# End of a selective scan loop by blocks, its prelude rebuilt, and three channel halves gated by GpSimd

**Profile.** The page is one execution under the profiler, slowest core; times in us unless marked ns, Lnnn a source line. Parts: engine busy times, 40 slices in busy tenths (PEclk is TensorE's granted clock), DMA queues, the critical chain, the costliest instruction groups (busy, mean ns, idle before and its releaser), DMA issues.

```text
span 1344.3 us, 14496 instructions
## 1 busy us (share of the span) xinstructions
PE 1169.9 (87%) x4978; PEld 617.1 (46%) x4978; DVE 972.0 (72%) x1393; ACT 798.7 (59%) x1097; POOL 549.8 (41%) x291
## 2 busy tenths in 40 slices
PE   5677599999988798999658999999999999797888
PEld 1231144444433343444435666666566666432554
DVE  4557899999986435325668999999899999623353
ACT  4454666666645324222657888888888888534542
POOL 8000288888850655453002545445445454500000
PEclk8879599999998899999869999999999999998999
DMA  3000255555531211111000000000000000000000
GB/s 117 0 2 8 94 183 189 180 191 182 187 129 68 70 34 39 39 41 28 0 2 14 21 15 15 21 14 21 15 14 21 15 15 15 1 0 0 1 1 32
DMA packets 30825, 68.35 MB, mean 51 GB/s; under 512 B 6072, under 2 KB 11736, under 8 KB 30488
## 3 DMA queue, kind: packets, MB, share of 16 engines
q1 hardware_dynamic: 30752, 67.43, 15.4%
HBM read 65.18 MB, written 1.44 MB: 50 GB/s over the span
## 4 chain that ended last, share of the span: by engine, by line
DVE 38%; PE 38%; ACT 17%; issue 5%; POOL 1%; DMA 0%; DVEq 0%; POOLq 0%; SPq 0%; ACTq 0%
DVE work L585 10%; DVE work L1412 6%; DVE work L1431 5%; ACT ps L487 5%; PE ps L880 5%; PE ps L1066 4%; PE ps L896 3%; PE ps L888 3%; ACT work L1273 3%; DVE yd L1476 3%; ACT work L1268 3%; PE ps L1107 2%; DVE work L1479 2%; PE ps L1675 1%; PE ps L1575 1%
## 5 line engine op out<-in xcount | busy, mean ns | idle before, releaser
L1540 POOL TENSOR_TENSOR ssum<-ssum,rs 128x1024 f32<-128x1024 f32 x32 | 77.1, 2408 | 221.3 <-DVE work L1412 219.0
L585 DVE TENSOR_TENSOR_SCAN work<-ps,work 128x1024 f32<-128x1024 f32 x64 | 146.6, 2290 | 8.8
L605 POOL TENSOR_TENSOR work<-work 128x1024 f32<-128x1024 f32 x43 | 102.5, 2383 | 116.7 <-DVE work L585 116.7
L1412 DVE SCALAR_TENSOR_TENSOR work<-work,w_t 128x1024 f32<-128x1024 f32 x96 | 123.3, 1285 | 24.2 <-ACT work L1273 21.9
L870 POOL TENSOR_TENSOR work<-work,ssum 128x1024 f32<-128x1024 f32 x32 | 77.0, 2406 | 127.7 <-DVE work L955 79.3
L409 PE MATMUL ps<-work,ident 128*128 128x512 f32 x256 | 123.0, 604 | 2.5 <-POOL work L605 2.4
L955 DVE TENSOR_TENSOR work<-work,ps 128x512 f32<-128x512 f32 x64 | 43.9, 687 | 109.4 <-PE ps L888 109.2
L487 ACT ACTIVATE ps<-work,A 128x1024 f32<-128x1024 f32 x64 | 71.6, 1119 | 83.3 <-DVE work L585 81.8
L934 ACT ACTIVATE work<-ps 128x512 f32<-128x512 f32 x64 | 38.1, 597 | 131.2 <-PE ps L880 131.2
L1548 POOL TENSOR_TENSOR yd<-yd,work 128x896 f32<-128x896 f32 x32 | 67.1, 2096 | 69.7 <-DVE work L1479 69.7
L1455 DVE SCALAR_TENSOR_TENSOR work<-work,ps 128x64 f32<-128x64 f32 x384 | 79.3, 275 | 6.2
(11 more groups left out here) (342 smaller groups left out, 2604.4 us busy)
## 6 DMA issues: line engine op xcount, KB each, us to landing
work<-bc_rows SPq DMA_DIRECT2D x43, 512.0 KB, 3.6
yd<-bc_rows SPq DMA_DIRECT2D x21, 512.0 KB, 3.7
rs<-w_rows SPq DMA_DIRECT2D x32, 256.0 KB, 3.4
ssum<-share_rows SPq DMA_DIRECT2D x32, 256.0 KB, 3.0
w_t<-in_tile_w SPq DMA_DIRECT2D x32, 195.5 KB, 2.4
work<-in_w SPq DMA_DIRECT2D x1, 2048.0 KB, 8.0
shared<-in_f SPq DMA_DIRECT2D x3, 512.0 KB, 5.8
work<-in_x SPq DMA_DIRECT2D x4, 256.0 KB, 3.5
```

The lines of the kernel that those rows point to most:

```text
L585: dve.tensor_tensor_scan(h, flat_pair(DABANK), h, 0.0, ALU.mult, ALU.add).then_inc(m0["scan"], 1)
L605: pool.tensor_tensor(HS[u % 4], HS[u % 4], CB[u % 3], ALU.mult).then_inc(m0["state"], 1)
L1412: c = dve.scalar_tensor_tensor(HC[u], HP[:, tap:tap + SEQ], par(u, "taps", tap), HC[u], ALU.mult, ALU.add)
L1540: pool.tensor_tensor(ssum[:, b, :], ssum[:, b, :], rs[:, :, :].rearrange("p k t -> p (k t)"), ALU.add).then_inc(m2["ss"], 1)
```

**Starting point.**

| | before |
|---|---|
| median of three runs | 1351.88 us (1346.26 to 1352.38) |
| the profiled execution | 1346.07 us, span 1344.3 us |
| TensorE, weight loads beside it | 1169.9 us (87%), 617.1 us (46%) |
| VectorE | 972.0 us (72%) |
| ScalarE | 798.7 us (59%) |
| GpSimd | 549.8 us (41%) |
| chain that ended last | DVE 38%, PE 38%, ACT 17%, issue 5% |
| first drive of the scan loop | starts at 154.72 us |
| last scan of the loop | ends at 381.98 us |
| first routing operation of layer 1 (L960) | starts at 421.37 us |

**Reference program.**

```python
def _mamba(u, ...):                        # u = layernorm(quantized x), D_INNER 256, D_STATE 16
    xz = u @ in_proj_w.T
    xs, z = jnp.split(xz, 2, axis=-1)
    xs = silu(causal_conv4(xs) + conv_b)
    dt, Bm, Cm = jnp.split(xs @ x_proj_w.T, [64, 80], axis=-1)
    dt = softplus(dt @ dt_proj_w.T + dt_proj_b)
    A = -jnp.exp(A_log)
    def step(h, inp):                      # lax.scan over the 1,024 tokens
        dt_s, B_s, C_s, x_s = inp
        h = h * jnp.exp(dt_s[..., None] * A) + (dt_s * x_s)[..., None] * B_s[:, None, :]
        return h, einsum('bds,bs->bd', h, C_s)
    y = (ys + D_param * xs) * silu(z)
    return y @ out_proj_w.T
out = qx + _mamba(layernorm(qx), ...)      # qx: x scaled by 128 / its group's peak, clipped

# experts of layer 0: probs = softmax(logits, axis=1); the two best of 8 per token give ind and w_tok
h = relu(x w1[e] + b1[e]); h = relu(h w2[e] + b2[e]); y = relu(h w3[e] + b3[e])
v = einsum('ebso,bse->eo', y, w_tok)
gate = einsum('bse,eo->bso', ind, v)       # x = x + out * silu(gate) ends the layer
```

**Patch.**

- The routing of layer 0 moves from ahead of the second norm to VectorE's wait for the projection, and its turn by TensorE takes 2 transposes and two trips through memory, where it took 16. The peak of a block is taken as the block comes.
- The first tap of the convolution moves to ScalarE, which reads the projection in PSUM. Projections, steps and convolutions of the two batches are interleaved; softplus is one activation; the split of B and C keeps one part with VectorE and gives two to GpSimd. The first six half steps of the experts (AHEAD) run in this prelude.
- Three of the four channel halves are summed and gated by GpSimd in the loop, two operations each, with ScalarE scaling by D. Two blocks are projected in the loop. The last half is read straight from PSUM, half by half, and its blocks go on under the norm of layer 1.
- In layer 1 the side work (SOFT) starts 5 steps later, and the first gate and up products one block later.

The diff, cut to its core (long runs of lines that are taken out stand in the listing above):

```diff
-        HS = [half for n in (3, 2) for half in (slot(n)[:, 0:SEQ], slot(n)[:, SEQ:])]
-        CB = [slot(13)[:, 0:SEQ], slot(13)[:, SEQ:], YD[:, :]]
+        HS = [half for n in (2, 3) for half in (slot(n)[:, 0:SEQ], slot(n)[:, SEQ:])]
+        CB = [YD[:, :], slot(13)[:, 0:SEQ], slot(13)[:, SEQ:]]
+        AHEAD = 6
+        OUTP_BANK = (2, 3, 4, 5)
+        MIX_BANK = (1, 0, 4, 5)
...
-            pe.wait_ge(f0["rt_out"], 1)
...
+            f0_turn_pe(pe)
+            def project_x(k):
                 b, h = divmod(k, NB // BATCH)
-                pe.wait_ge(m0["act"], m0["xs"] + MI * (b + 1))
+                pe.wait_ge(m0["xs"], MI * (b + 1))
+                if k == 0:
+                    pe.wait_ge(f0["rt_out"], 1)
                 if k >= 2:
-                    pe.wait_ge(m0["act"], m0["xd_out"] + k - 1)
+                    pe.wait_ge(m0["xd_out"], k - 1)
                     pe.wait_ge(m0["c_out"], k - 1)
...
                 for m in range(MI):
...
+                    mm = pe.matmul(ps[0:DR + 2 * DS, k % 2, :], W["x_proj"][:, m * (DR + 2 * DS):(m + 1) * (DR + 2 * DS)],
+                                   XS[:, MI * b + m, h * BL:(h + 1) * BL], start=(m == 0), stop=(m == MI - 1))
+                mm.then_inc(m0["xd"], 1)
+            def project_dt(k):
+                pe.wait_ge(m0["xd_out"], k + 1)
+                if k == 0:
+                    pe.wait_ge(m0["dt_ones"], 1)
+                    pe.wait_ge(m0["act"], m0["evac"] + 2 * MI * NB)
+                if k >= 2:
+                    pe.wait_ge(m0["delta"], k - 1)
+                for m in range(MI):
+                    mm = pe.matmul(ps[:, 4 + MI * (k % 2) + m, :], W["dt_proj"][:, m * P:(m + 1) * P], blk(dt_low, k), start=True, stop=True)
+                mm.then_inc(m0["dtp"], 1)
+            pe.wait_ge(load["pooled"], 16 * len(POOLED))
+            for v in range(3):
+                f0_experts_pe(pe, v)
+            project_x(0)
+            f0_experts_pe(pe, 3)
+            project_x(1)
+            project_dt(0)
+            f0_experts_pe(pe, 4)
+            project_dt(1)
+            f0_experts_pe(pe, 5)
+            project_x(2)
+            project_x(3)
+            project_dt(2)
+            project_dt(3)
...
-            pe.wait_ge(m0["dve"], m0["bc"] + NB)
+            pe.wait_ge(m0["b_lo"], NB // BATCH)
+            pe.wait_ge(m0["c_out"], NB)
...
-                f0_experts_pe(pe, u)
+                f0_experts_pe(pe, u + AHEAD)
                 if u >= 1:
                     add_up(u - 1)
+                if u in (len(UNITS) - 4, len(UNITS) - 3):
+                    out_project(pe, u - (len(UNITS) - 4))
+            pe.wait_ge(m0["drive"], len(UNITS))
+            f0_vector_pe(pe)
+            f0_mix_pe(pe, 0)
+            f0_mix_pe(pe, 1)
+            f0_mix_pe(pe, 2)
+            f0_mix_pe(pe, 3)
             add_up(len(UNITS) - 1)
...
+        def out_project(pe, k):
+            b, h = divmod(k, NB // BATCH)
+            if b == 0:
+                pe.wait_ge(m0["y_gated"], MI)
+                pe.wait_ge(f0["r3"], E * NB)
+            else:
+                pe.wait_ge(m0["y_gated"], 2 * MI - 1)
+                pe.wait_ge(m0["y_half"], h + 1)
+                pe.wait_ge(f0["act"], f0["g"] + k + 1)
+            for m in range(MI):
+                mm = pe.matmul(ps[:, OUTP_BANK[k], :], W["out_proj"][:, m * P:(m + 1) * P],
+                               XS[:, MI * b + m, h * BL:(h + 1) * BL], start=(m == 0), stop=(m == MI - 1))
+            mm.then_inc(m0["pe"], 1)
...
-                        act.activation(pad[:, MI * b + m, DC - 1 + h * BL:DC - 1 + (h + 1) * BL], ps[:, 4 + m, :],
-                                       ACT.Copy).then_inc(m0["act"], 1)
+                        act.activation(pad[:, MI * b + m, DC - 1 + h * BL:DC - 1 + (h + 1) * BL], ps[:, 4 + m, :], ACT.Copy)
+                        act.activation(DL[:, MI * b + m, h * BL:(h + 1) * BL], ps[:, 4 + m, :], ACT.Identity,
+                                       scale=V("conv_w", m * DC + DC - 1), bias=V("conv_b", m)).then_inc(m0["act"], 1)
...
+            def gate_xs(j):
+                act.wait_ge(m0["conv"], j + 1)
+                act.activation(XS[:, j, :], DL[:, j, :], ACT.Silu).then_inc(m0["xs"], 1)
+            def low_out(k):
+                act.wait_ge(m0["xd"], k + 1)
+                act.activation(blk(dt_low[0:DR, :], k), ps[0:DR, k % 2, :], ACT.Copy).then_inc(m0["xd_out"], 1)
+            def rows_out(k):
+                act.wait_ge(m0["bc"], k + 1)
+                act.activation(blk(bc_whole, k), ps[DR:DR + 2 * DS, k % 2, :], ACT.Copy).then_inc(m0["c_out"], 1)
+            def soft_plus(k):
+                b, h = divmod(k, NB // BATCH)
+                act.wait_ge(m0["dtp"], k + 1)
+                act.activation(DL[:, MI * b:MI * (b + 1), h * BL:(h + 1) * BL], pair(4 + MI * (k % 2)), ACT.Softplus).then_inc(m0["delta"], 1)
+            f0_turn_act(act)
+            for v in range(3):
+                f0_relus_act(act, v)
+            gate_xs(0)
+            gate_xs(1)
+            f0_relus_act(act, 3)
+            low_out(0)
+            f0_relus_act(act, 4)
+            low_out(1)
+            gate_xs(2)
+            f0_relus_act(act, 5)
+            rows_out(0)
+            rows_out(1)
+            gate_xs(3)
+            f0_relus_act(act, 6)
+            act.preload_act_table_set("softplus")
+            soft_plus(0)
+            soft_plus(1)
+            low_out(2)
+            low_out(3)
+            rows_out(2)
+            rows_out(3)
+            soft_plus(2)
+            soft_plus(3)
...
-                f0_experts_act(act, u)
+                if u >= 1:
+                    f0_relus_act(act, u + AHEAD)
+                if u % 2 == 0:
+                    f0_sum_act(act, u // 2)
                 if n == 1 and u > DS:
                     sum_out(u // DS - 1)
...
+                if n == 3:
+                    j = MI * b + m
+                    act.activation(XS[:, j, :], XS[:, j, :], ACT.Copy, scale=V("d", m)).then_inc(m0["xs_scaled"], 1)
...
+                dve.wait_ge(m0["dve"], m0["x1"] + k + 1)
+                dve.tensor_reduce(gam[:, 0, 2 * k:2 * k + 2], blk(X1, k).rearrange("p (g t) -> p g t", t=GL), AX.X, ALU.max,
+                                  apply_absolute_value=True).then_inc(m0["group_peak"], 1)
...
+            f0_route_dve(dve, own)
+            def convolve(j):
+                b, m = divmod(j, MI)
                 dve.wait_ge(m0["act"], m0["evac"] + 2 * MI * (NB // BATCH) * (b + 1))
...
+                for i in range(DC - 1):
+                    c = dve.scalar_tensor_tensor(DL[:, j, :], pad[:, j, i:i + SEQ], V("conv_w", m * DC + i),
+                                                 DL[:, j, :], ALU.mult, ALU.add)
+                    if i < DC - 2:
+                        own(c)
+                c.then_inc(m0["conv"], 1)
+            def high_part(k):
+                dve.wait_ge(m0["xd"], k + 1)
+                src = ps[DR:DR + 2 * DS, k % 2, :]
+                own(dve.tensor_copy(blk(parts[64:96, :], k), src))
+                if k >= 2:
+                    dve.wait_ge(m0["b_lo"], k - 1)
+                dve.tensor_tensor(bc_rest[:, k % 2, :], src, blk(parts[64:96, :], k), ALU.subtract).then_inc(m0["bc"], 1)
+            def step_x(b):
+                dve.wait_ge(m0["delta"], NB // BATCH * (b + 1))
+                for j in range(MI * b, MI * (b + 1)):
+                    dve.tensor_tensor(DX[:, j, :], DL[:, j, :], XS[:, j, :], ALU.mult).then_inc(m0["dtx"], 1)
+            convolve(0)
+            convolve(1)
+            convolve(2)
+            high_part(0)
+            high_part(1)
+            convolve(3)
+            high_part(2)
+            high_part(3)
+            step_x(0)
+            step_x(1)
+            dve.wait_ge(m0["dtx"], BATCH * MI)
...
+                if u == len(UNITS) - 1:
+                    dve.wait_ge(f0["summed"], E * NB)
+                    dve.tensor_reduce(vsum[:, :], vacc[:, :].rearrange("p (e k) -> p e k", k=NB), AX.X, ALU.add).then_inc(f0["dve"], 1)
...
+            dve.wait_ge(m0["ysum"], len(UNITS) - 2)
+            for k in range(2):
+                l0_out_dve(dve, own, k)
+        def l0_out_dve(dve, own, k):
+            dve.wait_ge(m0["pe"], m0["outp"] + k + 1)
+            dve.tensor_tensor(blk(S, k), ps[:, OUTP_BANK[k], :], blk(X1, k), ALU.add).then_inc(m0["s_out"], 1)
+            gate_block(dve, own, f0, m0["s_out"], 0, k)
+        def l0_last_dve(dve, own):
+            j = BATCH * MI - 1
+            dve.wait_ge(m0["ysum"], len(UNITS))
+            dve.wait_ge(m0["xs_scaled"], j + 1)
+            for h in range(NB // BATCH):
+                here = slice(h * BL, (h + 1) * BL)
+                own(dve.tensor_tensor(XS[:, j, here], XS[:, j, here], ps[:, YACC + h, :], ALU.add))
+                dve.tensor_tensor(XS[:, j, here], XS[:, j, here], zgate[MI - 1][:, (BATCH - 1) * SEQ + h * BL:(BATCH - 1) * SEQ + (h + 1) * BL],
```

(98 more changed lines are left out.)

210 lines of the change are left out of this document (57 added, 153 removed).

**Forecast.** It took engines waiting for one another to bound the prelude, VectorE the loop, and VectorE, TensorE and ScalarE in succession the end. 27 + 14 - 5 was given as 36 to 40 us gained: 1313 us, between 1298 and 1330.

**Outcome.** Change in run time: -3.2%.

The changed kernel takes 1307.24 us (median of four runs, 1303.23 to 1311.27), the kernel before beside it 1350.85 us. The ratio is 0.9683, with a 95% interval of 0.9644 to 0.9722. The profiled execution takes 1307.89 us, its span 1306.2 us, 38.1 us under the span before.

What follows compares the result with a forecast made beforehand.

Steps and rivals of the forecast that it cites:

- The prelude, 27 us forecast: Before the loop, norm, convolution and softplus stages together: the scan was to start some 27 us earlier.
- The norm stage: Before the loop: routing and its turn leave the path, so some 6 to 7 of 26.2 us gone.
- The convolution stage: Before the loop: four first taps go, ScalarE's extra evacuations overlap the 12 operations that stay; 3 us gone.
- the softplus stage: Before the loop: one activation for three, less split on VectorE, first batch under the convolution; 18 of 37.5 us gone.
- The step that called two thirds of the split's work a saving on VectorE: In the softplus stage: two thirds of the split's work leaves VectorE, counted within the 18 us gone, without its own size.
- The loop, 5 us of loss forecast: In the loop: GpSimd's six added operations delay TensorE's spreads, 1 to 2 us each half and at the start; 5 us charged.
- The feared stretch of the whole loop by 0.7 us a unit: Other side: experts' half steps and GpSimd's work stretch every loop unit, 45 us in all, about 1358 us; no separate chance.
- The end of the loop, 14 us forecast: After the loop: three halves and two projections gone, last blocks under the norm; 14 of 38.4 us gone.
- the forecast 24 us: After the loop: about 24 of the 38.4 us were expected to stay.
- Layer 1, forecast even: In layer 1: the shift of side work was taken as even, with no gain or loss.
- The terms 27, 14 and 5: Whole kernel: 27 us gained before the loop, 14 after it, 5 lost in it; given as 36 to 40 us gained.

**Why the prediction was right, and which of its terms were wrong.**

The forecast was 1313 us, between 1298 and 1330; the kernel took 1307.24 us, 43.6 us under the kernel before (ratio 0.9683, interval 0.9644 to 0.9722). The main cause is the prelude of the scan: VectorE starts its first drive at 128.51 us where it started at 154.72 us, 26.2 of the 38.1 us between the two profiled spans. The largest part of that is softplus in one activation. With Abs, Exp and Ln on ScalarE and two operations on VectorE put back, and all else kept, the first drive started at 141.95 us, 13.4 us later, and the kernel took 1318.89 us.

**The prelude, 27 us forecast, 26.2 us measured: right in the sum, not in the parts.** The norm stage, where routing left the path, was to lose 6 to 7 of its 26.2 us and lost 6.3 us, while the stages ahead of it took 1.4 us more. The convolution stage was to lose 3 us and took 2.3 us more (30.6 us for 28.3 us), since work of the first batch moved into it; the softplus stage was to lose 18 us and lost 23.6 us. Softplus accounts for 13.4 us, give or take the 2 us by which kernels with one and the same prelude differ. The step that called two thirds of the split's work a saving on VectorE was wrong in its effect: with the whole split back on VectorE the stretch from first convolution to first drive took 36.39 us, and 34.3 to 36.7 us in kernels with GpSimd's split. VectorE's four products of step and x took 1.76 us each beside GpSimd and 1.21 us alone. The Trainium skill, "GPSIMD Engine Reference", section "Specifications", says that GpSimd shares its SBUF interfaces with VectorE and that they collide when a VectorE instruction has two SBUF inputs; the trace agrees, these products have two such inputs. Running the first batch under the last convolution gave 3 us at most: with all four convolutions first, the first drive came 3.2 us later. About 5 us of the 21.3 us between the first convolution and the first drive have no run of their own. The first taps that went to ScalarE (3.2 us on VectorE before) and softplus on two channel halves at once (2.8 us, an estimate from the spacing of VectorE's operations) are the likely parts; that isn't shown.

**The loop, 5 us of loss forecast: right in its mechanism, too large in size.** I held that each half gated by GpSimd delays a spread of B by 1 to 2 us, and that the start of the loop waits 1 to 2 us. Each half cost one wait of 0.32 us, the start one of 0.72 us; the loop took 228.61 us for 227.26 us. GpSimd's product with C did come late, up to 2.3 us behind its scan for six units around each gating, but only 0.32 us of that reached VectorE; what took up the rest isn't shown. At the start ScalarE's second decay stood behind a step of the experts that waited for GpSimd, and GpSimd for its share to land (3.37 us). That wait is not a fixed cost: with the same prelude the second scan waited 0.72, 0.90, 2.83 and 2.86 us in four kernels. The feared stretch of the whole loop by 0.7 us a unit had no trace: scans of 2.291 us and drives of 1.198 us, as before.

**The end of the loop, 14 us forecast, 3.8 us measured: wrong.** I summed the work taken off VectorE and TensorE, and left out two things. First, TensorE's clock. In the changed kernel it is granted 0.53 of its clock from 379.0 to 392.7 us, in the main the lower of its two levels, 1.2 GHz, and TensorE is then never idle and sets the time. In the kernel with all four convolutions ahead of the split, whose end has the same code and in this place the full clock, 2.4 GHz, the end took 29.97 us instead of 35.61 us. The changed kernel was at the lower level from 361.2 to 368.0 us as well, and its last sum ended 9.7 us after the last scan, where it took 8.7 us in the other. Why one fell and the other didn't is open: in the 6.2 us ahead of the later fall, from 372.0 to 378.2 us, TensorE was busy 3.96 us, and in the same stretch of the kernel that kept its clock, from 373.5 to 379.7 us, 3.96 us too. The Trainium skill, "TensorE: Matmul & The Clock Gate", section "Part 1: The HAM clock gate (the "warmup" mystery)", has the same two levels and sets them by how busy the array has been; the trace agrees on the levels. Second, the chain through the expert mix: its sum is ready, turned, copied, multiplied, and Silu's table is loaded, and VectorE waits 3.93 us for the first gate after the last scan. With the last sum moved ahead in TensorE's queue it was ready 5.3 us after the last scan instead of 9.7 us, and the end still took 30.9 us, since VectorE's gates of the first two blocks stand ahead of the last half. No kernel here came nearer to the forecast 24 us than 29.97 us, and what the last 6 us between them are made of was not measured part by part. The in-loop gating is worth having all the same: with it back on VectorE after the loop the kernel took 1312.10 us, 6.4 us over the kernel with the convolutions first, which kept it and ran on the same chip.

**Layer 1, forecast even, 9.8 us gained: wrong.** I took the five steps' delay of the side work for a mere shift. Before, TensorE waited 17.8 us (six times, up to 5.1 us) for VectorE's softmax blocks at the start of the layer, when it had no expert outputs yet to compute between them; in the changed kernel it waited 8.5 us. With the side work alone at its old place layer 1 took 216.77 us instead of 207.50 us, and the kernel 1319.13 us. Of these 9.3 us TensorE was idle for 5.1 us and busy 4.2 us longer with the same 525 products, at a mean granted clock of 0.97 for 0.99. That the longer waits brought the lower clock isn't shown.

**The sum.** That the time came out close is in part luck. The terms 27, 14 and 5 add up to 36 us, not to the 39 us that stand behind 1313 us. The profiles show 38.1 us: 0.8 us less than forecast in the prelude, 10.2 us less at the end, 9.8 us more in layer 1, 3.7 us less loss in the loop and 0.3 us lost in the rest. So two misses of some 10 us cancel. The medians lie 43.6 us apart and the profiled executions 38.2 us: the kernel before took 1346.07 us when it was profiled, less than in any of the four executions behind its median (1346.26 to 1352.38 us). The 5.4 us between the two differences belong to no stretch.

**What to carry to other kernels.**

Where stages wait for one another, count the operations in the chain from engine to engine before the busy shares: one activation for three plus two on another engine was worth some 13 us, while moving a part of VectorE's work to GpSimd at the same place was worth nothing. A side task with long waits belongs where the engine that waits for it has other work in its queue; its place alone was worth 9.3 us, 4.2 us of it as matmuls at a higher clock. After a loop, draw the chain of waits of what remains, since work that is taken away there uncovers the next chain, and the forecast should have a range for a stage's clock.

**What the runs showed of the hardware that wasn't expected.**

- The same end of the loop took 29.97 to 35.73 us in kernels that differ only far ahead of it, or not in layer 0 at all, in step with TensorE's mean granted clock over it: 29.97 us at 0.94, 31.23 us at 0.89, 34.88 us at 0.79, 35.61 and 35.73 us at 0.71. That is more than the 3.8 us that this part of the change brought.
- A switch of ScalarE's table cost 1.28 us and no more here: in the changed kernel's timeline the operation before it ends at 116.36 us, and softplus starts at 117.67 us. The Trainium skill, "ScalarE: Activation LUTs", section "What ACT_TABLE_LOAD costs", gives 1283 ns for the load, which agrees, and a drain of about 1380 ns beside it, which this timeline doesn't show; the measurement decides.

```profile
115.67 0.69 ACT L772 ACTIVATE ssum<-ps,vec 128x512 f32<-128x512 f32 x1
...
116.37 1.28 ACT L533 ACT_TABLE_LOAD   x1
...
117.67 1.94 ACT L516 ACTIVATE work<-ps 128x1024 f32<-128x1024 f32 x2
```
